# Projection and scores as single fp32 products, other norms and final sums on other engines

## What was changed

- Projection and scores become one fp32 product each; the fp16 halves of u^T, of the projection and of the attention weight go, with the weight's maximum and scale.
- ScalarE only copies u^T and the projection from PSUM. All four first normalisations are on VectorE (before, two were on ScalarE).
- The experts' low halves are made by VectorE from PSUM, not by GpSimd from a lifted copy that ScalarE wrote.
- The convolution's taps arrive as one row ahead of the tokens, and TensorE turns them.
- Five final sums of two tiles move from VectorE to GpSimd; two of one tile stay.
- The call lists of all engines are reordered, and each sequence's two halves have a semaphore of their own for their end.

```diff
+            def turn_conv():
+
+                pe.wait_ge(one_made, 1)
+                pe.wait_ge(loaded["conv"], 16)
+                for k in range(2):
+                    last = nc.tensor.matmul(ps_y[1][:, k:k + 1], conv[:, k:2 * D:2], one[:, :], start=True, stop=True)
+                last.then_inc(conv_mm, 1)
...
             def project(b):
                 if b == 0:
-                    pe.wait_ge(attn_ready, 1)
-
-                pe.wait_ge(utlo_done, b + 1)
-                for n, (w, u) in enumerate(((attn_hi, uT_hi), (attn_hi, uT_lo), (attn_lo, uT_hi))):
-                    last = nc.tensor.matmul(ps_a[:, :], w[:, :], u[b][:, :], start=(n == 0), stop=(n == 2))
-                last.then_inc(p_mm, 1)
+                    pe.wait_ge(loaded["attn"], 16)
+
+                pe.wait_ge(ut_done, b + 1)
+                nc.tensor.matmul(ps_a[:, :], attn_w[:, :], uT[b][:, :], start=True, stop=True).then_inc(p_mm, 1)
 
             def scores(b, t):
                 i = b * J + t
                 if i >= 2:
 
                     pe.wait_ge(tanh_done, i - 1)
-                pe.wait_ge(phi_done, b + 1)
-                for n, (u, p) in enumerate(((uT_hi, pT_hi), (uT_lo, pT_hi), (uT_hi, pT_lo))):
-                    if n == 2:
-                        pe.wait_ge(plo_done, b + 1)
-                    last = nc.tensor.matmul(ps_s[t % 2][:, :], u[b][:, t * P:(t + 1) * P], p[b][:, :],
-                                            start=(n == 0), stop=(n == 2))
-                last.then_inc(s_mm, 1)
+                pe.wait_ge(pt_done, b + 1)
+                nc.tensor.matmul(ps_s[t % 2][:, :], uT[b][:, t * P:(t + 1) * P], pT[b][:, :],
+                                 start=True, stop=True).then_inc(s_mm, 1)
...
             pe.wait_ge(warm_made, 1)
-            keep_warm(ps_b, 11)
+            keep_warm(ps_b, 6)
+            turn_conv()
+            keep_warm(ps_b, 2)
             spread_conv_max()
-            keep_warm(ps_b, 2)
+            spread_emb_max()
             spread_rows(0)
+            keep_warm(ps_b, 4)
+            spread_taps()
+            spread_rows(1)
             keep_warm(ps_b, 1)
-            spread_emb_max()
-            spread_rows(1)
-            keep_warm(ps_b, 6)
-            spread_taps()
-            keep_warm(ps_b, 6)
-            spread_attn_max()
+            spread_rows(2)
             embed(0)
-            spread_rows(2)
-            keep_warm(ps_b, 2)
+            spread_rows(3)
             embed(1)
-            spread_rows(3)
             keep_warm(ps_b, 8)
             embed(2)
+            instruction_means()
             turn_u1(0)
-            instruction_means()
             embed(3)
             project(0)
             mean_products()
             spread_weight_max()
             scores(0, 0)
             scores(0, 1)
...
+            act.dma_start(conv[:, :], conv_weight.rearrange("d o k -> o (d k)")).then_inc(loaded["conv"], 16)
             act.dma_start(y[:, :], tokens).then_inc(y_loaded, 16)
-            act.dma_start(conv[:, :], conv_weight.rearrange("d o k -> d (o k)")).then_inc(loaded["conv"], 16)
...
-                nc.scalar.activation(expert_hi[:, es, :], centred, ACT.Copy, scale=inv_step[:, 2:3])
-                nc.scalar.activation(expert_lifted[:, es, :], centred, ACT.Copy, scale=inv_step[:, 2:3])\
+                nc.scalar.activation(expert_hi[:, es, :], centred, ACT.Copy, scale=inv_step[:, 2:3])\
                   .then_inc(expert_hi_done, 1)
...
-            def norm_1(b):
-                act.wait_ge(shift1_done[b], 1)
-                for j in range(J):
-                    nc.scalar.activation(u1[b][:, j, 0:D], h1[b][:, j, :], ACT.Identity,
-                                         bias=shift1[b][:, j:j + 1], scale=rstd1[b][:, j:j + 1]).then_inc(u1_done[b], 1)
-
-            def u1_hi(b):
+            def u1_out(b):
                 act.wait_ge(t_mm, b + 1)
-                nc.scalar.activation(uT_hi[b][:, :], ps_a[:, :], ACT.Copy, scale=LIFT).then_inc(uthi_done, 1)
-
-            def p_hi(b):
+                nc.scalar.activation(uT[b][:, :], ps_a[:, :], ACT.Copy).then_inc(ut_done, 1)
+
+            def p_out(b):
                 act.wait_ge(p_mm, b + 1)
-                nc.scalar.activation(pT_hi[b][:, :], ps_a[:, :], ACT.Copy, scale=PROJ_SCALE).then_inc(phi_done, 1)
+                nc.scalar.activation(pT[b][:, :], ps_a[:, :], ACT.Copy).then_inc(pt_done, 1)
...
-                nc.scalar.activation(th[t // 2][:, t % 2, :], ps_s[t % 2][:, :], ACT.Tanh, scale=unscale[:, 0:1])\
-                  .then_inc(tanh_done, 1)
+                nc.scalar.activation(th[t // 2][:, t % 2, :], ps_s[t % 2][:, :], ACT.Tanh).then_inc(tanh_done, 1)
...
-            def scale_attn():
-
-                dve.wait_ge(attn_max_mm, 1)
-                link(nc.vector.tensor_reduce(weight_top[:, 0:1], ps_s[0][:, 0:P], AX.X, ALU.max))
-                link(nc.vector.tensor_scalar(step_of[:, 0:1], weight_top[:, 0:1], 1.0 / LIFT, TINY,
-                                             ALU.mult, ALU.max))
-                powers(slice(0, 1))
-                nc.vector.tensor_scalar(unscale[:, 0:1], step_of[:, 0:1], 1.0 / (LIFT * LIFT * PROJ_SCALE),
-                                        None, ALU.mult).then_inc(attn_scaled, 1)
...
+            def experts_lo(half):
+                dve.wait_ge(expert_hi_done, half + 1)
+                es = slice(half * HE, (half + 1) * HE)
+                centred = ps_y[half][:, :].rearrange("p (e d) -> p e d", e=HE)
+                nc.vector.scalar_tensor_tensor(expert_lo[:, es, :], centred, inv_step[:, 2:3], expert_hi[:, es, :],
+                                               ALU.mult, ALU.subtract).then_inc(experts_ready, 1)
...
+                if b == 0:
+
+                    dve.wait_ge(mv1_done, 1)
+                    nc.vector.tensor_scalar(var1[0][:, :], mv1[0][:, :, 1], EPS, None, ALU.add).then_inc(var1_done[0], 1)
+
+            def norm_1(b):
 
                 dve.wait_ge(rstd1_done, b + 1)
                 for j in range(J):
                     nc.vector.tensor_scalar(u1[b][:, j, 0:D], h1[b][:, j, :], mv1[b][:, j, 0:1], rstd1[b][:, j:j + 1],
                                             ALU.subtract, ALU.mult).then_inc(u1_done[b], 1)
-
-            def u1_lo(b):
-                dve.wait_ge(uthi_done, b + 1)
-                nc.vector.scalar_tensor_tensor(uT_lo[b][:, :], ps_a[:, :], LIFT, uT_hi[b][:, :],
-                                               ALU.mult, ALU.subtract).then_inc(utlo_done, 1)
-
-            def p_lo(b):
-                dve.wait_ge(phi_done, b + 1)
-                nc.vector.scalar_tensor_tensor(pT_lo[b][:, :], ps_a[:, :], PROJ_SCALE, pT_hi[b][:, :],
-                                               ALU.mult, ALU.subtract).then_inc(plo_done, 1)
...
-            finish(1, 0, 2)
             add_expert(3, 0, 1)
             add_expert(3, 1, 0)
             add_expert(3, 0, 2)
             add_expert(3, 0, 3)
-            finish(1, 2, 2)
-            finish(2, 0, 2)
             add_expert(3, 1, 1)
             add_expert(3, 1, 2)
+            add_expert(3, 1, 3)
...
             rstd_2(0)
             probabilities(0)
             split_bias()
             rstd_2(1)
             probabilities(1)
-            rstd_2(2)
             add_odd(0, 0, 2)
             finish_on_pool(0, 0, 2)
-            rstd_2(3)
+            rstd_2(2)
             probabilities(2)
             add_odd(0, 2, 2)
             finish_on_pool(0, 2, 2)
+            rstd_2(3)
             add_odd(1, 0, 2)
+            add_odd(1, 2, 2)
             probabilities(3)
-            add_odd(1, 2, 2)
+            finish_on_pool(1, 0, 2)
             add_odd(2, 0, 2)
             add_odd(2, 2, 2)
+            finish_on_pool(2, 0, 2)
+            finish_on_pool(1, 2, 2)
             add_odd(3, 0, 2)
+            finish_on_pool(2, 2, 2)
             add_odd(3, 2, 1)
+            finish_on_pool(3, 0, 2)
             add_odd(3, 3, 1)
```

More of the change, by code:

```diff
@@ L71, in tower_kernel @@
         emb_q = sb("emb_q", [P, D], fp32)
-        conv = sb("conv", [P, 2], fp32)
+        conv = sb("conv", [1, D * 2], fp32)
+        one = sb("one", [1, 1], fp32)
         taps_round = sb("taps_round", [P, 2], fp32)
@@ L153, in tower_kernel @@
         rstd1 = sets("rstd1_", [P, J], fp32)
[L154 to L157, removed]
+        uT = sets("uT", [P, S], fp32)
+        pT = sets("pT", [P, S], fp32)
         th = sets("th", [P, 2, S], fp32, 2)
@@ L228, in tower_kernel @@
         rows_mm = sem("rows_mm")
+        one_made = sem("one_made")
+        conv_mm = sem("conv_mm")
         conv_max_found = sem("conv_max_found")
@@ L266, in tower_kernel @@
         mv1_done = sem("mv1_done")
-        var1_done = sem("var1_done")
+        var1_done = [sem(f"var1_done{b}") for b in range(B)]
         rstd1_done = sem("rstd1_done")
-        shift1_done = [sem(f"shift1_done{b}") for b in range(B)]
         u1_done = [sem(f"u1_done{b}") for b in range(B)]
         t_mm = sem("t_mm")
```

(273 more changed lines are left out.)

133 lines of the change are left out of this document (28 added, 105 removed).

## The program it belongs to

```python
# x: [32, 512] token ids; D = 128, E = 8 experts, top 2; quant = max-abs rounding to +-127 steps
e = quant(emb)[x]                                    # [32, 512, 128]
h = relu(depthwise causal conv(e, quant(conv), 2 taps))
u = layernorm(h)
scores = tanh((u @ W_attn) @ u^T)                    # per sequence, 512 x 512
h = h + softmax(scores) @ u
v = layernorm(h)
combine = top-2 weights of softmax(v @ gate_w + router_gamma)
mod_e = gam_e * (v @ expert_w[e] + expert_b[e]) + beta_e
out = h + sum_e combine_e * mod_e
```

## The kernel as it stood

| | before |
| --- | --- |
| median of 3 runs | 92.67 us (92.15 to 92.87) |
| the profiled execution | 91.55 us, span of its slowest core 89.8 us |
| cores | 87.2 to 89.8 us |
| busy over the span: TensorE, VectorE, ScalarE, GpSimd | 78.5, 73.6, 56.4, 42.6 us |
| TensorE busy in 10 to 20, 20 to 30, ... 70 to 80 us | 9.65, 9.89, 10.00, 9.71, 9.80, 9.15, 9.86 us |
| TensorE busy in 80 to 89.8 us | 2.50 us |
| VectorE busy in the same stretches, 10 to 80 us | 8.40, 8.20, 7.89, 8.72, 9.23, 9.72, 9.74 us |
| ScalarE in them | 4.40, 8.46, 9.68, 6.37, 6.29, 6.44, 8.37 us |
| GpSimd in 60 to 70, 70 to 80, 80 to 89.8 us | 6.99, 9.06, 4.84 us |
| granted TensorE clock, 10 to 80 us | 1.00 |
| chain that ended last | VectorE 42%, TensorE 35%, issue 7%, ScalarE 7% |

### Its profile

The page is one execution under the profiler, slowest core; times in us unless marked ns, Lnnn a source line. Parts: engine busy times, 40 slices in busy tenths (PEclk is TensorE's granted clock), DMA queues, the critical chain, the costliest instruction groups (busy, mean ns, idle before and its releaser), DMA issues.

```text
span 89.8 us, 1847 instructions; the slowest of 8 cores (87.2 to 89.8 us)
## 1 busy us (share of the span) xinstructions
PE 78.5 (87%) x525; PEld 49.6 (55%) x525; DVE 73.6 (82%) x325; ACT 56.4 (63%) x134; POOL 42.6 (47%) x103
## 2 busy tenths in 40 slices
PE   4699999989999999999998999999897999976300
PEld 3355887746449767699444596896434432422000
DVE  4027579999795886967999889999999999999990
ACT  2409134564999899992677993530959879774300
POOL 5770005023017972158104240097369989999800
PEclk9999999999999999999999999999999999999955
DMA  1248700000000000000000000000000110001241
GB/s 27 33 64 208 201 8 7 0 0 4 0 0 0 0 0 11 0 4 0 0 0 0 11 0 0 0 0 0 0 7 0 65 52 4 0 0 39 78 175 58
DMA packets 3611, 2.37 MB, mean 26 GB/s; under 512 B 625, under 2 KB 3214, under 8 KB 3602
## 3 DMA queue, kind: packets, MB, share of 16 engines
q1 hardware_dynamic: 3450, 2.25, 9.0%
q10 hardware_dynamic: 152, 0.01, 0.1%
HBM read 1.21 MB, written 1.05 MB: 25 GB/s over the span
## 4 chain that ended last, share of the span: by engine, by line
DVE 42%; PE 35%; issue 7%; ACT 7%; DMA 3%; POOL 2%; ACTq 1%; DVEq 0%
DVE acc L1216 17%; PE ps_o L526 6%; PE ps_s L510 5%; PE ps_b L359 5%; DVE h L1091 3%; DMA conv<-n_L_tok_conv_weight_dram 3%; ACT th L786 3%; DVE out_sb L1227 3%; DVE acc L1205 2%; ACT probs L795 2%; PE ps_y L453 2%; PE ps_y L368 2%; PE ps_o L474 2%; DVE stats L1099 2%; PE ps_a L489 2%
## 5 line engine op out<-in xcount | busy, mean ns | idle before, releaser
L526 PE MATMUL ps_o<-u,probs 128*128 128x129 f32 x128 | 15.4, 276 | 0.1
L526 PEld LDWEIGHTS ps_o<-u,probs 128*128 128x128 f32 x128 | 14.9, 192 | 0.9 <-ACT probs L795 0.6
L1216 DVE SCALAR_TENSOR_TENSOR acc<-ps_y,combine_y,acc 128x128 f32<-128x128 f32 x40 | 13.8, 346 | 0.6 <-PE ps_y L591 0.2
L822 ACT ACTIVATE y_odd<-ps_y,combine_y 128x128 f32<-128x128 f32 x40 | 11.4, 374 | 4.6 <-PE ps_y L591 4.5
L786 ACT ACTIVATE th<-ps_s,unscale 128x512 f32<-128x512 f32 x16 | 10.5, 686 | 2.9 <-PE ps_s L510 2.9
L1591 POOL TENSOR_TENSOR half_sums<-y_odd 128x512 f32<-128x512 f32 (+1 forms) x9 | 10.5, 1170 | 0.0
L1541 POOL TENSOR_TENSOR var<-mv,eps 128x4 f32<-128x4 f32 x4 | 0.8, 200 | 18.1 <-DVE mv L1059 18.1
L591 PE MATMUL ps_y<-expert_hi,h2T_hi 128*128 128x512 f16 x20 | 7.5, 377 | 1.9 <-DVE acc L1216 1.2
L359 PE MATMUL ps_b<-warm 128*128 128x256 f16 x36 | 7.8, 372 | 1.1 <-DVE warm L1231 1.1
L795 ACT ACTIVATE probs<-th 128x1024 f32<-128x1024 f32 x8 | 8.5, 1059 | 0.2
L1216 DVE SCALAR_TENSOR_TENSOR acc<-ps_s,combine_y,acc 128x128 f32<-128x128 f32 x24 | 8.2, 343 | 0.2
(11 more groups left out here) (250 smaller groups left out, 188.0 us busy)
## 6 DMA issues: line engine op xcount, KB each, us to landing
out_dram<-out_sb SPq DMA_DIRECT2D x3, 256.0 KB, 2.1
expert_w<-in_L_ffn_expert_w_dram SPq DMA_DIRECT2D x1, 512.0 KB, 5.8
beta_w<-in_L_ffn_beta_w_dram SPq DMA_DIRECT2D x1, 512.0 KB, 6.8
out_dram<-out_sb SPq DMA_DIRECT2D x2, 128.0 KB, 1.8
attn_w<-n_attention_weights_dram SPq DMA_DIRECT2D x1, 64.0 KB, 3.2
emb<-in_L_tok_emb_weight_dram SPq DMA_DIRECT2D x1, 56.0 KB
y<-in_x_dram ACTq DMA_DIRECT2D x1, 8.0 KB
emb<-in_L_tok_emb_weight_dram SPq DMA_DIRECT2D x1, 6.5 KB
```

The source lines that it names most:

```text
L526: last = nc.tensor.matmul(o, probs[b % 2][:, t, s * P:(s + 1) * P], u1[b][:, t, 0:D + 1], start=(t == 0), stop=(t == J - 1))
L822: last = nc.scalar.activation(y_odd[i // 2 % 4][:, i % 2, n, :], y, ACT.Copy, scale=combine_y[b][:, j, HE + n:HE + n + 1])
L1216: nc.vector.scalar_tensor_tensor(acc[b][:, j, :], y_slot(b, j)[0][0][:, e * D:(e + 1) * D], combine_y[b][:, j, e:e + 1], acc[b][:, j, :], ...
```

## Timing with the edit

Change in run time: +1.9%.

| | before | after |
| --- | --- | --- |
| median | 92.45 us (4 runs, 92.15 to 92.87) | 93.56 us (4 runs, 93.48 to 93.65) |
| ratio | | 1.019, 95% interval 1.0118 to 1.0261 |
| profiled execution, span of its slowest core | 91.55, 89.8 us | 93.54, 91.8 us |
| TensorE, VectorE, ScalarE, GpSimd busy | 78.5, 73.6, 56.4, 42.6 us | 82.3, 70.2, 50.9, 43.6 us |

The kernel became slower, where a small gain was forecast. The slowest run before is still faster than the fastest run after. The medians are 1.1 us or 1.2% apart; the recorded ratio is 1.019, above what these runs alone give.

The account below looks back on a forecast made before the run. TensorE was taken to bound most of the kernel: 68 us of work plus 5.2, 2 us of gaps and 0.8 earlier start end near 85.2; 4 behind give a span near 89, median 2.9 above. Forecast 91.6 us, range 89.3 to 94.0.

Parts of the forecast that it names:

- TensorE bounds most of the kernel: Between 10 and 80 us TensorE is busy in about 98% of the time, at full granted clock.
- Each product grows by 0.26 us, 5.2 us in all: On TensorE, 16 scores and 4 projections each grow by 0.26 us from 0.65 us per half-precision trio: +5.2 us.
- Four of the six us of TensorE's gaps close: After the first embedding TensorE has some 6 us of gaps, 2.7 behind 80 us; 2 us were to be left.
- VectorE loses about 6 us net: Low halves, most weight scaling and five final sums leave VectorE; about 3.5 us comes back, net loss about 6 us.
- Five final sums go from VectorE to GpSimd, 3.7 us of relief: Five final sums, 3.7 us, leave VectorE; GpSimd loses 2.3 and takes 3.6 us where about nine tenths busy.
- TensorE ends near 85.2 us, and the last sums and the store take 4 us behind it: At the kernel's end, TensorE finishes near 85.2 us with 2 us of gaps left; 4 us follow, span near 89.
- The start gains 0.8 us: Taps arriving in one row and the attention weight's measuring being gone give a 0.8 us earlier start.
- The median lies 2.9 us above the span: For the whole kernel, the measured median was taken to lie 2.9 us above the profiled span.
- The way to the slower side: Gaps inside 10 to 80 us are dependencies, none closes: about 94.3 us; slower by over 1% had chance 0.25.

## Review

### Why the prediction was wrong

The prediction was 91.6 us, in a range of 89.3 to 94.0, with a gain of over 1% as the likeliest case; the kernel got slower, 93.56 us against 92.45. The main cause of the loss is the price of the fp32 products on TensorE. Two versions of the old kernel that lack the same VectorE work and differ in this price took 94.54 and 91.26 us, which is 3.5% or 3.2 us once each is set against the old kernel on its chip. What the fp32 products save on VectorE brought only 0.9 us by itself. In the new kernel, half-precision products at the old price brought the time to 92.03 us, 0.3% under the old kernel: 1.5 us less than the new one by the medians, 2.0 us by the ratios to the old kernel on each chip.

This price stood in the sum, and too high. The step that failed is what was set against it: the five final sums moved to GpSimd were counted as pure relief, and the tail, which is the stretch from the end of TensorE's last product to the end of the span, was put at 4 us, while it took 6.2 us.

- **TensorE bounds most of the kernel.** Right for the new kernel. The share of TensorE in the chain of waits rose from 35 to 66%, and seven products more at its start, which put the first embedding 1.5 us back, made the span 1.7 us longer. In the old kernel VectorE had the larger share, 42%.
- **Each product grows by 0.26 us, 5.2 us in all.** Right in kind and oversized: the chain after shows 1.72 us for two fp32 products of 512 columns, 0.86 each against 0.65 for three half-precision ones, so 0.21 and 4.3 us. The row used, from 23.83 to 25.65 us of the old kernel, is 0.1 us longer than two such products; why, no row shows. The Trainium skill, page "FP8 and Floating Point Precision", section "TensorE Precision Notes", says that true fp32 takes four passes through the array. The trace agrees: 0.86 us is four times the 0.215 us of one half-precision pass.
- **Four of the six us of TensorE's gaps close.** Met, as far as TensorE's own line goes: from the start of the third embedding to the start of the last product it took 70.4 us against 70.0, though the 20 products between cost 4.3 us more, so about 3.9 us closed (an estimate). But some 2 us of this came with the moved sums and went out again behind the last product: with the five sums put back on VectorE the same stretch took 72.4 us, and the tail 4.5 us instead of 6.2. What the low halves and the weight's scale bring by themselves is small. They lay mostly ahead of 50 us, where TensorE is full. In 20 to 50 us VectorE was busy 22.0 us instead of 24.8 and waited longer: 2.3 us for attention products where it had been 1.5, 1.1 us for the gate where it had been 0.6, and once 1.5 us for ScalarE. From 50 us on it had 36.2 us of work in both kernels.
- **VectorE loses about 6 us net.** Its busy time fell by 3.4 us, from 73.6 to 70.2. Why by so much less was not isolated.
- **Five final sums go from VectorE to GpSimd, 3.7 us of relief.** Counted as a gain, and no run shows one. In the old kernel this move alone cost 1.3 us (93.39 us, ratio 1.0138): GpSimd was already 9.06 of 10 us busy from 70 to 80 us, the last odd sums came later, and VectorE waited 2.8 us for them, while TensorE was done 1.0 us earlier. In the new kernel the move back made nothing faster: 94.3 us, 0.3% above by the ratios and 0.7 us by the medians, and up to 0.6 us of that is a lower TensorE clock at the end of that run. That GpSimd was full had been noted, but no term of the sum carried it.
- **TensorE ends near 85.2 us, and the last sums and the store take 4 us behind it.** The first was nearly met, at 85.6 us. The second is the step that failed: the tail took 6.2 us. It had been 4.8 us in the old kernel already, so the 4 had no ground. GpSimd works from 85.05 to 89.1 us with no gap over 0.2 us, two of the moved sums of 0.7 us each stand ahead of the last odd sums in its list, and VectorE waits 0.83 and 0.24 us for it. Against the old kernel the tail grew by 1.4 us, out of the 2.0 by which the span grew. The price of the products does not set its length: with the old price TensorE ended 1.5 us earlier and the tail was still 6.3 us. Whether the two sums placed behind the last odd sums would have saved it was not tested.
- **The start gains 0.8 us.** The first embedding did start 1.5 us earlier, 9.25 against 10.79 us. But the first two embeddings ran at half speed, 1.83 us instead of 0.90 each, and the third started at 14.85 against 14.59 us. The gain was spent before 15 us, so this term was 1.1 us too good.
- **The median lies 2.9 us above the span.** That set the median of 92.67 us beside the span of a faster execution. Like with like it is 1.8 us before (91.55 less 89.8) and 1.7 after. The error helped: the span was missed by 2.8 us (89 against 91.8), the time by 2.0. The sum itself gives 91.9 us, 0.3 above what was forecast.
- **The way to the slower side, 94.3 us, was dependencies in the gaps, so that none closes.** Its number came close to 93.56 by luck, by another way: the gaps closed and the tail grew.

What the other parts of the change are worth (norms, experts' low halves, taps, the new order) was not run apart. The fp32 products with the low halves gone made the old kernel 2.3 us slower (94.54 us, ratio 1.0247), and the whole change 1.1 us by medians or 1.8 by the ratio, so the rest together gave back 0.5 to 1.1 us.

### What to carry to other kernels

Work removed from the second busiest engine is worth what it does in the stretch where it lies: where another engine is full, it turns into waiting. So a trade of VectorE work for TensorE work is priced by stretch, not by the sums over the whole profile, and the added work counts nearly at full size wherever the chain sits on TensorE (3.2 of 4.3 us here). Before a sum is moved to an engine with a full queue at the end, find what else in that queue the last operations wait for, and give the stretch behind the last product a term of its own, measured in the kernel before. Take span and time from the same execution.

### What the runs showed of the hardware

- TensorE ran at half speed though it was hardly idle. The first stretch of the profile after has it busy 8.77 of 10 us with a granted clock of 1.00, yet 16 products of the embedding took 1.83 us at 9.3 us and 0.90 us at 15 us. Eight of them, 1024 columns, start 0.84 and 0.45 us apart: the first is the rate of the 1.2 GHz level, the second about that of 2.4. The granted clock of the rows doesn't show the difference, the spacing does. The old kernel, with 26 warm products before its first embedding, was at full speed from 10.8 us; the new one has 13, and with 20 its first embedding still ran at half speed, at 10.7 us. What makes the difference was not isolated. The Trainium skill, page "TensorE: Matmul & The Clock Gate", section "What's actually happening", says that the throttled state is the default and that activity releases it; the traces agree in the order, slow first and fast later.
- At the end of the new kernel with the five sums back on VectorE, TensorE waited 1.39 us, ran three products 0.22 us apart, waited 1.22 us, and ran the last three 0.43 us apart. Here the row agrees: the granted clock is 1.00 from 84.8 to 86.8 us and 0.51 from 86.8 to 88.4, the lower level.
- VectorE's sum of two tiles from SBUF (128x256) took 0.41 us at 79.44 us of the old kernel, while GpSimd was between two operations for 0.17 of these 0.41 us, and 1.91 us for two at 80.93 us, with GpSimd at its own sums nearly throughout. The Trainium skill, page "Advanced Engine Details and Errata", section "GPSIMD Details", says that GpSimd shares a read and a write interface with VectorE and conflicts with its instructions that have two inputs in SBUF. The rows fit that, as does the mean of 775 ns that the profile before has for these sums; no run took GpSimd's work away to show it.
